# Experts' gate and up with the weights stationary, their biases as columns, the values' bias through Wo

## The chip, the cores and the metric

The kernel runs on one core of a Trainium2 chip. A core has a matrix engine (TensorE, PE below; its weight loads are listed as PEld), a vector engine (DVE), a scalar engine (ACT), a general engine (POOL), and SyncE (SP), which issues transfers. Each engine has its own instruction stream, and the streams meet at semaphores. The metric is the device time of one launch in microseconds.

## The reference

```
x = x + 0.5 * ffn(layernorm(x))      # 2048 tokens of 512
x = x + attn(layernorm(x))           # 4 sequences of 512, one head of 128
x = x + 0.5 * ffn(layernorm(x))      # same weights as the first

def ffn(xt):
    scores = softmax(xt @ router_w + router_b) + router_bias
    # the 2 best groups of 4 experts, then the 2 best experts in them: gate[token, expert]
    for e in range(16):
        h = silu(xt @ w1[e] + b1[e]) * (xt @ w2[e] + b2[e])      # 512 -> 128
        y += gate[:, e] * (h @ w3[e] + b3[e])                    # 128 -> 512
    return y + silu(xt @ sw1 + sb1) * (xt @ sw2 + sb2) @ sw3 + sb3

def attn(xt):
    q, k, v = split(xt @ Wqkv + bqkv)
    return softmax(q @ k.T * scale) @ v @ Wo + bo
```

## The kernel before

The program is written by hand, engine by engine: five functions under `nc.Block()`, one stream each, and named semaphores between them. No scheduler moves anything; an engine runs its stream in the written order.

A layer of experts works on blocks. Routing on DVE (`route_choose`, `route_slots`, `route_index`) sorts the 4096 pairs of token and expert by expert, pads each expert to whole blocks of 128, and leaves three tables: `gidx` (which token each row of a block is), `sidx` (where its result goes) and `eid` (the expert of each block). There are NB = 47 blocks in each of the two layers, always 47, the spare ones empty. Products are made of 16-bit halves: each operand is split into a high and a low part, and three products (high by high, high by low, low by high) give the sum.

For block b the steps are: POOL gathers 128 rows from memory (`gather`, L376); PE transposes them, four 128x128 products with the identity (`block_T`, L852); ACT copies the high part out (`block_copy_T`, L575), DVE makes the low part (`block_low`, L1223); PE computes gate and up (`block_gate_up`); ACT takes the silu of the gate (`block_act`, L569); DVE multiplies by up (`block_h`, L1211); PE transposes h (`block_h_T`, L882); DVE makes its two parts (`block_hT`, L1216, L1218); PE computes the down product (`block_down`, L890 for the bias and L641 for three products of 512 columns); DVE copies the result (`block_out`, L1232); POOL scatters it (`scatter`, L382). On PE one turn of the loop in `experts` is: gate and up of block b, the transpose of rows b + 2, the transpose of h of block b - 1, the down product of block b - 2.

In gate and up the tokens are stationary (128x128, loaded for each product) and the weights of gate and up move, 256 columns wide, at an address that depends on the expert: one product for the bias (L868), eight for high tokens by high and low weights (L871, L872), four for low tokens by high weights (L875). The expert's number comes from `eid` by `experts_of` (L857), which loads four numbers at a time into registers of PE's sequencer. For each product at such an address the program has one register instruction (ISA in the order, FUSED_REGOPS in the trace); L875 uses the addresses of L871 again. Where an instruction needs a second semaphore, a separate wait stands ahead of it in the stream (EVENT_SEMAPHORE in the trace). I call these two kinds, which PE's sequencer runs itself, sequencer operations.

The bias of gate and up is kept as three 16-bit parts that sum to it (`b12`), made once near the start by `bias_parts` on DVE (L1252 to L1265), ahead of `low_part("f0", 3, i)` for the last 512 tokens. The bias of the values in attention is in the same tile and added by one product for each 128 tokens (L780).

Weights are split into parts by ACT (L589) and DVE (L980) during the first 147 us, beside the routing.

Of the kernel before, what the change touches and what calls it, by code (L numbers as in the profile page):

```python
# [5 lines left out]
P = 128  # L6
# [7 lines left out]
E = 16  # L14
# [38 lines left out]
def macaron_kernel(nc, x_in, keep_in, once_in, rw_in, w12_in, w3_in, sw12_in, sw3_in, wqkv_in, wo_in, bo_in, out):  # L53
# [3 lines left out]
    with ExitStack() as ctx:  # L57
# [20 lines left out]
        b12 = sb("b12", [P, 2 * FI], BF16)  # L78
# [4 lines left out]
        sel_bv = sb("sel_bv", [P, P], BF16)  # L83
# [14 lines left out]
        s16 = sb("s16", [P, 16 * 6])  # L98

# [49 lines left out]
        e_h = ex1[:, 1792:2048].rearrange("p (s n) -> p s n", s=2)  # L149
        e_hT = work[:, 5632:5888].bitcast(F16).rearrange("p (s v n) -> p s v n", s=2, v=2)  # L150
# [49 lines left out]
        ehT_s, ehTc_s = sem("block_h_transposed"), sem("block_h_transposed_copied")  # L200
# [100 lines left out]
        def _(sp):  # L301
# [46 lines left out]
        def _(pool):  # L348
# [91 lines left out]
            pool.wait_ge(bo_in_s, 16)  # L440
# [15 lines left out]
        def _(act):  # L456
# [120 lines left out]
            def experts(l):  # L577
                for b in range(AHEAD - 1):
                    block_copy_T(l, b)
                for b in range(NB):  # L580
                    block_act(l, b)
                    if b + AHEAD - 1 < NB:
                        block_copy_T(l, b + AHEAD - 1)

# [45 lines left out]
        def _(pe):  # L630
# [131 lines left out]
            def qkv(g, n):  # L762
# [13 lines left out]
                for i in range(GT):  # L776
                    for c in range(KC):
                        ins = pe.matmul(bank[5][:, i * P:(i + 1) * P], src[:, c, i * P:(i + 1) * P], wqkv[:, c, 2 * HD:3 * HD],
                                        start=(c == 0), stop=False)
                    ins = pe.matmul(bank[5][:, i * P:(i + 1) * P], sel_bv[:, :], b12[:, 0:HD], start=False, stop=True)  # L780
# [80 lines left out]

            def block_gate_up(l, b, e):
                s, r = b % 2, b % AHEAD
# [3 lines left out]
                o = bank[3 + s][:, 0:2 * FI]  # L867
                pe.matmul(o, eoh[:, b:b + 1].to_broadcast([P, P]), b12[:, :], start=True, stop=False)  # L868
                weights = lambda c, v: w12p[:, c, bass.ds(e * (4 * FI) + v * 2 * FI, 2 * FI)]
                for c in range(KC):  # L870
                    pe.matmul(o, xgT[:, r, c, 0, :], weights(c, 0), start=False, stop=False)  # L871
                    pe.matmul(o, xgT[:, r, c, 0, :], weights(c, 1), start=False, stop=False)  # L872
                pe.wait_ge(glo_s, l * NB + b + 1)
                for c in range(KC):
                    ins = pe.matmul(o, xgT[:, r, c, 1, :], weights(c, 0), start=False, stop=(c == KC - 1))  # L875
                ins.then_inc(egu_s, 1)

            def block_h_T(l, b):
                pe.wait_ge(eh_s, l * NB + b + 1)
                if b:  # L880
                    pe.wait_ge(ehTc_s, l * NB + b)
                pe.transpose(bank[5][:, 0:P], e_h[:, b % 2, :], ident).then_inc(ehT_s, 1)  # L882

            def block_down(l, b, e):
                s = b % 2
                pe.wait_ge(ehTc_s, l * NB + b + 1)
# [4 lines left out]
                product(o, lambda v: e_hT[:, s, v, :], lambda v: w3p[:, bass.ds(e * (2 * D) + v * D, D)], False, True).then_inc(ed_s, 1)  # L891

            def experts(l):
# [5 lines left out]
                pe.wait_ge(eid_s, l + 1)  # L899
                ids = experts_of(0, 4)  # L900
                for b in range(NB + 2):
# [8 lines left out]
                    if 1 <= b <= NB:  # L910
                        block_h_T(l, b - 1)
# [11 lines left out]
            experts(0)  # L923
            for i in range(GT):
                fill("a", 0, i)
            pe.wait_ge(attw_s, 32)
# [11 lines left out]
        def _(ve):  # L938
# [245 lines left out]
            def route_index(l):  # L1184
# [20 lines left out]
                ve.tensor_copy(eid[0:1, EIDS:EIDS + NBP], eb[0:1, :])  # L1205
# [201 lines left out]
```

## Time and profile before

| | us |
|---|---|
| median of 3 runs | 676.37 (676.11 to 678.09) |
| the profiled execution | 674.91 |
| its span, first to last instruction | 672.6 |
| experts of the first layer, first product of block 0 to that of block 46 | 148.76 to 278.86 |
| experts of the second layer, the same | 499.41 to 628.40 |

The profiled execution took 2.3 us more than its span and 1.5 us less than the median of the runs. Times in the rows count from the start of the span. A matmul's duration in the trace is modelled and holds its way through the array; the pace of a run of matmuls is read from the distance of their starts.

### The profile page before, as it was taken

How to read it: one execution, taken by the hardware profiler on the slowest of the kernel's cores; microseconds unless marked ns; L12 is line 12 of the kernel's file. 1: busy time of each engine (PE TensorE's matmuls, PEld its weight loads, DVE VectorE, ACT ScalarE, POOL GpSimd, SP SyncE). 2: the span in 40 equal slices, each digit the busy share in tenths (PEclk: the TensorE clock that was granted, in tenths of full speed). 3: DMA queues.
4: the chain of work that ended last, by engine and by line, in shares of the span. 5: the costliest groups of instructions: out<-in, count | busy, mean ns of one | idle time of the engine just before them, and what ended most of it. 6: DMA issues, size and time to landing. Idle time of an engine off the chain costs nothing.

```text
span 672.6 us, 11100 instructions
## 1 busy us (share of the span) xinstructions
PE 552.5 (82%) x3678; PEld 368.9 (55%) x3716; DVE 487.7 (73%) x1009; ACT 230.5 (34%) x457; POOL 329.7 (49%) x296
## 2 busy tenths in 40 slices
PE   1485877849999999809879999989959999999970
PEld 1243333428777777504648566544347777777520
DVE  3888799976777777659887663749847777777588
ACT  1335765243333333103515343453323333333130
POOL 0363354765777776403140303054667677775360
PEclk9988998969999999957999999999979999999985
DMA  8875700044444521083200100110026454520099
GB/s 324 314 290 186 296 1 1 0 156 132 163 157 147 188 95 33 2 308 98 95 32 32 50 14 17 63 48 1 0 68 199 139 165 158 168 96 17 10 382 357
DMA packets 35554, 84.15 MB, mean 125 GB/s; under 512 B 8618, under 2 KB 8746, under 8 KB 34352
## 3 DMA queue, kind: packets, MB, share of 16 engines
q0 software_dynamic: 15040, 33.60, 15.3%
q1 hardware_dynamic: 13408, 37.13, 15.0%
q10 hardware_dynamic: 7056, 12.74, 5.0%
q8 instruction: 34, 0.56, 0.3%
q14 instruction: 16, 0.13, 0.1%
HBM read 61.92 MB, written 37.22 MB: 147 GB/s over the span
## 4 chain that ended last, share of the span: by engine, by line
PE 56%; DVE 27%; issue 6%; ACT 4%; DMA 3%; POOL 3%; ACTq 0%; another core or an unknown queue 0%; DVEq 0%; SPq 0%; POOLq 0%
PE bank L641 13%; PE bank L871 6%; PE bank L872 6%; PE bank L875 6%; PE bank L852 6%; DVE x L963 4%; DVE x L961 4%; DVE w L980 3%; DVE st L989 3%; PE bank L771 2%; PE bank L813 2%; PE bank L890 2%; PE bank L805 2%; PE bank L650 2%; PE bank L868 2%
## 5 line engine op out<-in xcount | busy, mean ns | idle before, releaser
L382 POOL DMA_INDIRECT y_d<-xT,sidx x94 | 95.3, 1014 | 58.5 <-DVE xT L1232 52.9
L376 POOL DMA_INDIRECT work<-xn_d,gidx x94 | 99.4, 1058 | 39.0 <-issue 25.7
L871 PE MATMUL bank<-w,xT 128*128 x376 | 89.1, 277 | 0.0
L872 PE MATMUL bank<-w,xT 128*128 x376 | 89.0, 276 | 0.0
L351 POOL TENSOR_TENSOR rstd<-veps,mhalf 128x4 f32<-128x4 f32 x12 | 13.5, 1121 | 144.8 <-DVE veps L998 144.8
L569 ACT ACTIVATE xT<-bank 128x128 f32<-128x128 f32 x94 | 26.1, 278 | 169.9 <-PE bank L875 169.9
L1211 DVE TENSOR_TENSOR xT<-xT,bank 128x128 f32<-128x128 f32 x94 | 27.0, 287 | 76.5 <-ACT xT L569 76.5
L641 PE MATMUL bank<-xT,sw 128*128 128x512 f16 x336 | 78.7, 393 | 4.4 <-ACT shared L494 2.2
L641 PE MATMUL bank<-w,work 128*128 x282 | 76.2, 379 | 1.6
L1223 DVE TENSOR_TENSOR xT<-bank,xT 128x512 f16<-128x512 f32 x94 | 63.8, 679 | 5.5 <-ACT xT L575 5.5
L852 PE MATMUL bank<-keep,work 128*128 128x128 f32 x376 | 58.5, 279 | 10.7 <-DMA work<-xn_d,gidx 10.7
L1232 DVE COPY xT<-bank 128x512 f32<-128x512 f32 x94 | 63.9, 680 | 0.9 <-PE bank L641 0.9
L575 ACT ACTIVATE xT<-bank 128x512 f16<-128x512 f32 x94 | 56.0, 597 | 15.8 <-PE bank L852 15.8
L641 PEld LDWEIGHTS bank<-xT,sw 128*128 128x128 f16 x336 | 33.1, 101 | 45.2 <-issue 7.4
L369 POOL TENSOR_TENSOR x<-x,work 128x512 f32<-128x512 f32 x32 | 46.5, 1466 | 22.9 <-ACT work L518 22.5
L875 PE MATMUL bank<-w,xT 128*128 x376 | 57.0, 275 | 0.0
L650 PE MATMUL bank<-keep,xn 128*128 128x128 f32 x144 | 24.9, 313 | 33.5 <-DVE xn L1014 33.3
L852 PEld LDWEIGHTS bank<-keep,work 128*128 128x128 f32 x376 | 45.1, 144 | 13.1 <-issue 6.3
L650 PEld LDWEIGHTS bank<-keep,xn 128*128 128x128 f32 x144 | 20.0, 161 | 46.5 <-DVE xn L1014 25.3
L871 PEld LDWEIGHTS bank<-w,xT 128*128 128x128 f16 x376 | 37.2, 99 | 14.2
L471 ACT ACTIVATE xT<-bank 128x512 f16<-128x512 f32 (+1 forms) x44 | 25.7, 597 | 52.0 <-PE bank L650 50.7
L980 DVE SCALAR_TENSOR_TENSOR w<-w 128x512 f16<-128x512 f32 x46 | 39.0, 866 | 6.0 <-ACT w L589 5.5
(181 smaller groups left out, 1102.8 us busy)
## 6 DMA issues: line engine op xcount, KB each, us to landing
xT<-y_d SPq DMA_DIRECT2D x16, 512.0 KB, 7.4
w<-w_in SPq DMA_DIRECT2D x7, 1024.0 KB, 6.4
xn_d<-xn ACTq DMA_DIRECT2D x20, 256.0 KB, 2.0
work<-y_d SPq DMA_DIRECT2D x10, 512.0 KB, 7.5
x<-x_in SPq DMA_DIRECT2D x4, 1024.0 KB, 12.9
out<-x ACTq DMA_DIRECT2D x16, 256.0 KB, 5.6
w<-w_in SPq DMA_DIRECT2D x1, 3584.0 KB, 11.6
xn_d<-work ACTq DMA_DIRECT2D x12, 256.0 KB, 2.2
```

The costliest lines, as they stand in the source:

```text
L376: pool.indirect_dma_start(xg[:, s, :], None, xn_d[l][:, :], bass.IndirectOffsetOnAxis(ap=gidx[:, b:b + 1], axis=0), bounds_check=last_toke ...
L382: pool.indirect_dma_start(y_d[l][:, :], bass.IndirectOffsetOnAxis(ap=sidx[:, b:b + 1], axis=0), yo[:, s, :], None, bounds_check=last_resul ...
L575: nc.scalar.activation(xgT[:, b % AHEAD, :, 0, :], bank[b % 2][:, :].rearrange("p (c n) -> p c n", c=KC), ACT.Copy).then_inc(gTc_s, 1)
L641: ins = pe.matmul(o, lhs(l_part), rhs(r_part), start=start and l_part + r_part == 0, stop=stop and l_part == 1)
L650: ins = pe.transpose(bank[k % 2][:, c * P:(c + 1) * P], xn_slots[XN_AT[LN_AT[kind, g, i]]][:, c * P:(c + 1) * P], ident)
L852: ins = pe.transpose(bank[s][:, c * P:(c + 1) * P], xg[:, r, c * P:(c + 1) * P], ident)
L871: pe.matmul(o, xgT[:, r, c, 0, :], weights(c, 0), start=False, stop=False)
L872: pe.matmul(o, xgT[:, r, c, 0, :], weights(c, 1), start=False, stop=False)
L875: ins = pe.matmul(o, xgT[:, r, c, 1, :], weights(c, 0), start=False, stop=(c == KC - 1))
L980: ve.scalar_tensor_tensor(out=low, in0=w, scalar=WS, in1=high, op0=ALU.mult, op1=ALU.subtract).then_inc(wlo_s, 1)
L1223: ve.tensor_tensor(xgT[:, r, :, 1, :], bank[b % 2][:, :].rearrange("p (c n) -> p c n", c=KC), xgT[:, r, :, 0, :], ALU.subtract).then_inc(g ...
L1232: ve.tensor_copy(yo[:, r, :], bank[6 + b % 2][:, :]).then_inc(yo_s, 1)
```

## The change

Four parts.

1. Gate and up are exchanged: the weights are stationary (128x128, gate and up apart) and the tokens move, 128 columns. So h comes out transposed, and its transpose on PE goes. There are 24 products of 128 columns in place of 12 of 256 and the bias.
2. The biases of gate and up become columns, one for each block, made once a layer by two products (`block_biases`) of the experts' biases with a one-hot of the blocks' experts; ACT copies them to `hb`. The gate's is the bias of the silu activation, the up's is added in DVE's multiplication. DVE writes h to the third quarter of the same bank, ACT makes its high part and DVE its low part. Banks 3 to 5 take turns, and `e_hT` has four slots.
3. `bias_parts` and the tile for the value bias go from DVE's stream near the start.
4. The values' bias goes through `Wo` once: one product after the first layer's experts, added to `bo` by DVE before `combine`. The sixteen products in attention go. POOL waits for that sum in place of the load of `bo`.

The diff, without declarations of semaphores and tiles:

```diff
@@ SyncE, among the first loads
+            sp.dma_start(eb12[:, :], once_in[0:E, S_B12:S_B12 + 2 * FI]).then_inc(eb_s, 16)
@@ POOL, after experts(0)
-            pool.wait_ge(bo_in_s, 16)
+            pool.wait_ge(bva_s, 1)
@@ ACT
+            def block_biases(l):
+                act.wait_ge(hbp_s, l + 1)
+                for n, scale in ((0, 1.0), (1, WS)):
+                    nc.scalar.activation(hb[:, n, :], bank[2][:, n * NBP:(n + 1) * NBP], ACT.Copy, scale=scale).then_inc(hb_s, 1)
             def block_act(l, b):
-                nc.scalar.activation(e_silu[:, s, :], bank[3 + s][:, 0:FI], ACT.Silu, scale=1.0 / WS).then_inc(esilu_s, 1)
+                if b >= 2:
+                    act.wait_ge(eh_s, l * NB + b - 1)
+                else:
+                    act.wait_ge(hb_s, 2 * (l + 1))
+                nc.scalar.activation(e_silu[:, s, :], bank[3 + b % 3][:, 0:P], ACT.Silu, bias=hb[:, 0, b:b + 1],
+                                     scale=1.0 / WS).then_inc(esilu_s, 1)
+            def block_h_high(l, b):
+                act.wait_ge(eh_s, l * NB + b + 1)
+                if b >= HSLOTS:
+                    act.wait_ge(ed_s, l * NB + b - HSLOTS + 1)
+                nc.scalar.activation(e_hT[b % HSLOTS][:, 0, :], bank[3 + b % 3][:, 2 * P:3 * P], ACT.Copy).then_inc(ehhi_s, 1)
@@ PE
-                    ins = pe.matmul(bank[5][:, i * P:(i + 1) * P], sel_bv[:, :], b12[:, 0:HD], start=False, stop=True)
+            def block_biases(l):
+                if l == 0:
+                    pe.wait_ge(eb_s, 16)
+                pe.wait_ge(eid_s, l + 1)
+                for n in range(2):
+                    ins = pe.matmul(bank[2][:, n * NBP:(n + 1) * NBP], eb12[:, n * FI:(n + 1) * FI], eohf[:, :], start=True, stop=True)
+                ins.then_inc(hbp_s, 1)
             def block_gate_up(l, b, e):
-                if b >= 2:
-                    pe.wait_ge(eh_s, l * NB + b - 1)
-                pe.matmul(o, eoh[:, b:b + 1].to_broadcast([P, P]), b12[:, :], start=True, stop=False)
-                    pe.matmul(o, xgT[:, r, c, 0, :], weights(c, 0), start=False, stop=False)
-                    pe.matmul(o, xgT[:, r, c, 0, :], weights(c, 1), start=False, stop=False)
+                if b >= 3:
+                    pe.wait_ge(ehlo_s, l * NB + b - 2)
+                for n in range(2):
+                    for c in range(KC):
+                        pe.matmul(o[n], weights(n, c, 0), xgT[:, r, c, 0, :], start=(c == 0), stop=False)
+                        pe.matmul(o[n], weights(n, c, 1), xgT[:, r, c, 0, :], start=False, stop=False)
+                    if n == 0:
+                        pe.wait_ge(glo_s, l * NB + b + 1)
+                    for c in range(KC):
+                        ins = pe.matmul(o[n], weights(n, c, 0), low[c], start=False, stop=(c == KC - 1))
-            def block_h_T(l, b):
-                pe.transpose(bank[5][:, 0:P], e_h[:, b % 2, :], ident).then_inc(ehT_s, 1)
@@ PE, after experts(0)
+            pe.wait_ge(attw_s, 32)
+            pe.matmul(bank[2][:, :], keep[:, C_BQKV + 2:C_BQKV + 3].to_broadcast([P, P]), wo, start=True, stop=True).then_inc(bv_s, 1)
@@ DVE
+                ve.tensor_scalar(eohf[:, :], eb[0:E, :], keep[0:E, C_EMOD:C_EMOD + 1], None, ALU.is_equal)
             def block_h(l, b):
-                ve.tensor_tensor(e_h[:, s, :], e_silu[:, s, :], bank[3 + s][:, FI:2 * FI], ALU.mult).then_inc(eh_s, 1)
+                ve.scalar_tensor_tensor(out=o[:, 2 * P:3 * P], in0=o[:, P:2 * P], scalar=hb[:, 1, b:b + 1], in1=e_silu[:, b % 2, :],
+                                        op0=ALU.add, op1=ALU.mult).then_inc(eh_s, 1)
-            def block_hT(l, b):        # a cast and a subtraction from bank 5
+            def block_h_low(l, b):     # the subtraction alone, after block_low(l, b + AHEAD - 1)
@@ DVE, near the start
-            def bias_parts(dst, col, n, mask, scratch):
-            ve.tensor_copy(sel_bv[:, :], once(S_SELV, P))
-            settle(bias_parts(b12[:, :], S_B12, 2 * FI, C_MASK, (1792, 1920)))
@@ DVE, after experts(0)
+            ve.wait_ge(bo_in_s, 16)
+            ve.wait_ge(bv_s, 1)
+            ve.tensor_tensor(bo[:, :], bank[2][:, :], bo[:, :], ALU.add).then_inc(bva_s, 1)
```

On PE, in the middle of a layer of experts, from the end of gate and up of one block to the start of the next, this stood before (`w` is a tile of weights, `eoh` the one-hot of the blocks' experts, `keep` holds the identity):

```order
L875 MATMUL bank<-w,xT 128x256 x3
L852 MATMUL bank<-keep,work 128x128 [waits block_low_parts,gathered1]
L852 MATMUL bank<-keep,work 128x128 x3
L882 MATMUL bank<-keep,xT 128x128 [waits block_h_transposed_copied,block_h]
L890 MATMUL bank<-b,eoh 128x512 [waits block_h_transposed_copied]
L641 ISA
L641 MATMUL bank<-w,work 128x512
L641 ISA
L641 MATMUL bank<-w,work 128x512 x2
L868 MATMUL bank<-b,eoh 128x256 [waits block_h,block_transposed_copied]
L871 ISA
L871 MATMUL bank<-w,xT 128x256
```

and this stands there now (L906 and L907 are the new L871 and L872, L911 the new L875, L876 the new L852, L920 and L666 the new L890 and L641):

```order
L911 MATMUL bank<-xT,w 128x128 x4
L876 MATMUL bank<-keep,work 128x128 [waits block_low_parts,gathered1]
L876 MATMUL bank<-keep,work 128x128 x3
L920 MATMUL bank<-b,eoh 128x512 [waits block_h_low_parts]
L666 ISA
L666 MATMUL bank<-w,work 128x512
L666 ISA
L666 MATMUL bank<-w,work 128x512 x2
L906 ISA [waits block_h_low_parts,block_transposed_copied]
L906 MATMUL bank<-xT,w 128x128
L907 ISA
L907 MATMUL bank<-xT,w 128x128
```

A product at an expert's address still has its register instruction, and there are sixteen such products in a block's gate and up in place of eight; L868 and L882 are gone.

On DVE, near the start, between the constants and the low parts of the last 512 tokens, this stood before:

```order
L1301 CAST sel_bv<-work 128x128
L1302 MEMSET ones 128x128
L1258 CAST work<-work 128x256
L1259 TENSOR_TENSOR work<-work 128x256 [waits vector_step]
L1260 CAST work<-work 128x256 [waits vector_step]
L1261 TENSOR_TENSOR work<-work 128x256 [waits vector_step]
L1262 TENSOR_SCALAR work<-work,keep 128x256 [waits vector_step]
L1263 SCALAR_TENSOR_TENSOR work<-work,keep 128x256 [waits vector_step]
L1264 SCALAR_TENSOR_TENSOR work<-work,keep 128x256 [waits vector_step]
L1265 CAST b<-work 128x256 [waits vector_step]
L971 TENSOR_TENSOR xT<-bank,xT 128x4x128 [waits transposed_copied,vector_step]
```

and this stands there now (L1000 is the new L971, L1009 the new L980):

```order
L1315 CAST tri<-work 128x128
L1316 MEMSET ones 128x128
L1000 TENSOR_TENSOR xT<-bank,xT 128x4x128 [waits transposed_copied]
L1009 SCALAR_TENSOR_TENSOR w<-w 128x2x256 [waits weights_high_parts,w12_loaded1]
L1009 SCALAR_TENSOR_TENSOR w<-w 128x2x256 [waits weights_high_parts]
L1000 TENSOR_TENSOR xT<-bank,xT 128x4x128 [waits transposed_copied]
```

The nine rows that made the parts of the bias and the tile for the value bias are gone, and the low parts come right behind the constants.

## Rows read from the trace of the kernel before

**Rows 1.** Busy time by stage: stretch, its length, busy us, granted clock, DMA

```profile
185.00:240.00 55.00, 54.69 (x422) 42.73 (x427) 39.41 (x99) 17.26 (x40) 39.86 (x40) 1.00 0.47 157
...
300.00:340.00 40.00, 33.94 (x154) 21.80 (x155) 33.12 (x70) 14.11 (x28) 9.59 (x8) 0.87 0.32 106
```

**Rows 2.** PE in order of time, one block: start us, us, what

```profile
200.10 0.27 PE L868 MATMUL bank<-b,eoh 128*128 128x256 bf16 x1
...
201.08 0.60 PE L875 MATMUL bank<-w,xT 128*128 x4
201.52 0.60 PE L852 MATMUL bank<-keep,work 128*128 128x128 f32 x4
...
202.06 0.38 PE L890 MATMUL bank<-b,eoh 128*128 128x512 bf16 x1
202.28 0.81 PE L641 MATMUL bank<-w,work 128*128 x3
202.93 0.27 PE L868 MATMUL bank<-b,eoh 128*128 128x256 bf16 x1
```

**Rows 3.** L857, then L850, 165 to 168.2 us: ns min/median/max, first and last start

```profile
L857 PEldq TENSOR_LOAD <-eid x1: 1004/1004/1004, 165.2 to 165.2; - x1
...
L850 PEldq EVENT_SEMAPHORE  x2: 51/51/51, 166.3 to 168.1; - x2
```

**Rows 4.** Register operations of L871, then L872, 148.6 to 149.7 us

```profile
L871 PEldq FUSED_REGOPS  x4: 46/46/46, 148.8 to 149.5; - x4
...
L872 PEldq FUSED_REGOPS  x4: 46/46/46, 148.9 to 149.7; - x4
```

**Rows 5.** PE in order of time, the first block at the lower clock

```profile
149.14 0.42 PE L872 MATMUL bank<-w,xT 128*128 x1
149.35 0.42 PE L871 MATMUL bank<-w,xT 128*128 x1
```

**Rows 6.** Busy time by stage, two stretches ahead of the first layer's experts

```profile
62.00:68.00 6.00, 5.56 (x31) 2.83 (x32) 4.64 (x9) 3.46 (x6) 1.26 (x1) 0.50 0.18 69
...
100.00:147.00 47.00, 31.31 (x187) 14.82 (x187) 44.24 (x64) 21.79 (x38) 30.05 (x21) 0.89 0.13 45
```

**Rows 7.** POOL in order of time, one block

```profile
200.03 1.03 POOL L376 DMA_INDIRECT work<-xn_d,gidx  x1 [0.30 <-issue]
201.53 1.02 POOL L382 DMA_INDIRECT y_d<-xT,sidx  x1 [0.48 <-DVE xT L1232]
```

**Rows 8.** L881, then L850, the waits of one block from 202.5 to 205.2 us

```profile
L881 PEldq EVENT_SEMAPHORE  x1: 51/51/51, 202.9 to 202.9; - x1
...
L850 PEldq EVENT_SEMAPHORE  x1: 51/51/51, 204.8 to 204.8; - x1
```

**Rows 9.** All engines in order of time, the end of the first layer's experts

```profile
280.48 0.28 ACT L569 ACTIVATE xT<-bank 128x128 f32<-128x128 f32 x1 [2.12 <-PE bank L875]
...
281.74 0.30 PE L882 MATMUL bank<-keep,xT 128*128 128x128 f32 x1 [0.33 <-DVE work L1218]
...
283.85 0.69 DVE L1232 COPY xT<-bank 128x512 f32<-128x512 f32 x1 [0.21 <-PE bank L641]
...
290.91 0.75 DVE L961 SCALAR_TENSOR_TENSOR x<-shared,gates,x 128x512 f32<-128x512 f32 x1 [6.37 <-DMA shared<-y_d]
```

**Rows 10.** DVE in order of time, near the start

```profile
56.26 0.22 DVE L1301 CAST sel_bv<-work 128x128 bf16<-128x128 f32 x1
...
61.69 0.69 DVE L971 TENSOR_TENSOR xT<-bank,xT 128x512 f16<-128x512 f32 x1
...
71.70 0.41 DVE L1102 SCALAR_TENSOR_TENSOR work<-bank,keep 128x256 f32<-128x256 f32 x1
```

**Rows 11.** ACT in order of time, the same stretch

```profile
57.07 0.60 ACT L471 ACTIVATE xT<-bank 128x512 f16<-128x512 f32 x1 [0.21 <-issue]
```

**Rows 12.** PE in order of time, the same stretch

```profile
62.44 0.26 PE L663 MATMUL bank<-rw,xT 128*128 128x32 f16 x3 [4.48 <-DVE xT L971]
```

**Rows 13.** PE's weight loads in order of time, the routing table

```profile
130.57 0.47 PEld L758 LDWEIGHTS bank<-work 128*128 128x128 f16 x16 [2.97 <-DVE work L1182]
```

More of the change, by code:

```diff
@@ L148, in macaron_kernel @@
         e_silu = ex1[:, 1536:1792].rearrange("p (s n) -> p s n", s=2)
-        e_h = ex1[:, 1792:2048].rearrange("p (s n) -> p s n", s=2)
-        e_hT = work[:, 5632:5888].bitcast(F16).rearrange("p (s v n) -> p s v n", s=2, v=2)
+        HSLOTS = 4
+        e_hT = [a.bitcast(F16)[:, n * 2 * P:(n + 1) * 2 * P].rearrange("p (v n) -> p v n", v=2)
+                for a in (work[:, 5632:5888], ex1[:, 1792:2048]) for n in range(2)]
         xn_slots = [xn[:, n, :] for n in range(2)] + [work[:, 2048 + n * D:2048 + (n + 1) * D] for n in range(6)]
@@ L778, in qkv @@
                         ins = pe.matmul(bank[5][:, i * P:(i + 1) * P], src[:, c, i * P:(i + 1) * P], wqkv[:, c, 2 * HD:3 * HD],
-                                        start=(c == 0), stop=False)
-                    ins = pe.matmul(bank[5][:, i * P:(i + 1) * P], sel_bv[:, :], b12[:, 0:HD], start=False, stop=True)
+                                        start=(c == 0), stop=(c == KC - 1))
                 ins.then_inc(qkv_s, 1)
@@ new lines, in block_gate_up @@
+                o = [bank[3 + b % 3][:, n * P:(n + 1) * P] for n in range(2)]
+                weights = lambda n, c, v: w12p[:, c, bass.ds(e * (4 * FI) + v * 2 * FI + n * FI, FI)]
+                low = [xgT[:, r, c, 1, :] for c in range(KC)]
+                for n in range(2):
[6 more added lines that the diff above has]
+                        ins = pe.matmul(o[n], weights(n, c, 0), low[c], start=False, stop=(c == KC - 1))
@@ L890, in block_down @@
                 pe.matmul(o, eoh[:, b:b + 1].to_broadcast([P, P]), b3[:, :], start=True, stop=False)
-                product(o, lambda v: e_hT[:, s, v, :], lambda v: w3p[:, bass.ds(e * (2 * D) + v * D, D)], False, True).then_inc(ed_s, 1)
+                product(o, lambda v: e_hT[b % HSLOTS][:, v, :], lambda v: w3p[:, bass.ds(e * (2 * D) + v * D, D)], False, True).then_inc(ed_s, 1)
             def experts(l):
@@ L1250, in _ @@
             once = lambda c, n: work[:, c:c + n]
-            def bias_parts(dst, col, n, mask, scratch):
-                raw = once(col, n)
-                hi, mid = (work[:, c:c + n // 2].bitcast(BF16) for c in scratch)
-                acc = work[:, 1280:1280 + n]
-                m = [keep[:, mask + k:mask + k + 1] for k in range(3)]
-                settle(ve.tensor_copy(hi, raw))
-                settle(ve.tensor_tensor(raw, raw, hi, ALU.subtract))
-                settle(ve.tensor_copy(mid, raw))
-                settle(ve.tensor_tensor(raw, raw, mid, ALU.subtract))
-                settle(ve.tensor_scalar(acc, hi, m[0], None, ALU.mult))
-                settle(ve.scalar_tensor_tensor(out=acc, in0=mid, scalar=m[1], in1=acc, op0=ALU.mult, op1=ALU.add))
-                settle(ve.scalar_tensor_tensor(out=acc, in0=raw, scalar=m[2], in1=acc, op0=ALU.mult, op1=ALU.add))
-                return ve.tensor_copy(dst, acc)
             low_part("f0", 0, 0)
```

41 lines of the change are left out of this document (16 added, 25 removed).

## The prediction

> **What bounds the kernel now.** I read the busy times by stage first, since the change sits in two stages alone. In the middle of a layer of experts [rows 1] PE is busy 54.69 of 55 us at the full granted clock (1.00, 2.4 GHz), while DVE has 39 and POOL 40: there PE decides. PE in order of time over one block [rows 2] shows how: the first product of a block starts at 200.10, that of the next at 202.93, so a block takes 2.83 us, and its pieces stand without a gap: gate and up with their bias from 200.10 to 201.52 (13 products of 256 columns, 0.11 each), four transposes and that of h to 202.06 (0.11 each), then four products of 512 columns to 202.93 (0.22 each). Ninety-four blocks at this pace are 266 of 673 us.
>
> The trace also shows PE's sequencer, which runs the register instructions and separate waits itself. The reader is to see its pace. After a load of expert numbers, when it is late and waits for nothing, one turn of its loop runs from the wait L850 at 166.3 to the next at 168.1 [rows 3]. In that turn stand 14 sequencer operations: 8 register instructions of gate and up, 2 of the down product, and 4 waits (L881, L888, L866, L850). That is 1.8 / 14 = 0.13 us each, though one lasts only 46 to 51 ns. It is not PE's array that holds them back: in the first block eight register instructions of L871 and L872 take 7 steps in 0.9 us [rows 4], again 0.13, while the products start 0.21 apart [rows 5]. In most blocks the sequencer so needs some 1.8 of 2.83 us, is ahead, and waits.
>
> Ahead of the first layer's experts DVE decides: 44.24 of 47 us busy from 100 to 147 [rows 6].
>
> **The change, part by part.**
>
> *PE's array, a block.* 24 products of 128 columns: half of 0.11 is 0.055 each, 1.32 us; it was 12 x 0.11 = 1.32 as well. The bias (0.11) and the transpose of h (0.11) go. Left: 1.32 + 0.44 + 0.86 = 2.62 us, an estimate from [rows 2]. That is 0.21 under 2.83. POOL would then be nearly level: gather and scatter are 1.03 + 1.02 and at least 0.30 of issue ahead of each [rows 7], 2.65 us.
>
> *PE's sequencer, a block.* The order shows what the columns do not: each product at an expert's address has its register instruction, and the halved products are twice as many. 16 + 2 register instructions and 3 waits make 21 operations, at 0.13 us 2.73 us. Every fourth block loads expert numbers, and from that load to the next operation pass 166.3 - 165.2 = 1.1 us [rows 3]; before, the sequencer's lead hid it. Twelve loads in 47 blocks are 0.28 us a block. Sum: 3.01 us. This is more than the array's 2.62, so what is late next is the sequencer, and the array starves within gate and up. I expect 3.01 in place of 2.83: 0.18 us for each of the 86 blocks that now run at 2.83 (43 a layer; the first two and the last of a layer have less in them), 15.5 us, and 0.3 a layer for those others, 0.6.
>
> The pace is the term on which all hangs. From below: the four operations of L871 in [rows 4] alone give 0.7 / 6 = 0.117, and 2.74 us a block, 7.7 us less than now over 86. From above: in a block where the sequencer is far ahead, 13 operations take from 202.9 to 204.8 [rows 8], 0.146, and 3.35 us, 45 us more. I take 0.13, the pace of a whole turn without a wait. That a load at a register's address costs the sequencer what a product at one does, no row shows; I take it as equal.
>
> Here the Trainium skill speaks against me. Its page "Runtime: NRT & Kernel Launch", section "Instruction fetch mechanics", has a floor of some 20 cycles for an instruction in the sequencer. Worked out as an estimate with that page alone, 21 operations would be under 0.4 us, the loads 0.28, and the array would decide. The trace does not agree: its 0.13 us is several times that. What this would make of the time is the first rival.
>
> *Latencies.* ACT gets a copy of h, 128 columns wide like its silu, which needs 0.28 [rows 9]; DVE loses a cast of that width. Down of block b stands two turns, some 6 us, behind its gate and up; silu, product, copy and subtraction, all of that width, are some 1.2 us and four handoffs. PE's new waits (the low part of h of two or three blocks before) are met long before; behind them stands all of PE's stream, so if one were late each us would be lost whole. At a layer's end no such cover is left, but the transpose, 0.30 [rows 9], drops out of the chain (the cast only changes its engine): 0.3 us off for each layer.
>
> *The bias parts near the start.* DVE has the work from 56.26 (L1301) to 61.69, where the first low part of the last tokens follows [rows 10]: 5.4 us. That low part waited for DVE alone, since ACT's copy ended at 57.07 + 0.60 = 57.67 [rows 11]; PE stood idle 4.48 us for it [rows 12], and its clock was 0.50 (1.2 GHz) from 62 to 68 [rows 6]. Routing starts at 71.70 [rows 10], and from 100 to 147 DVE is nearly full [rows 6], so what is won here should arrive at the experts. Bounds: 4.0 us (61.69 less 57.67) and 7 (with 2.5 for the products that would keep the full clock). I take 5.0, near DVE's own 5.4.
>
> *Attention.* Sixteen products of 128 columns go. At 0.055 each that is 0.9 us if PE decides there, at most 1.8, at least nothing. I take 0.9.
>
> *At nothing.* The product of the value bias with `Wo` and DVE's addition stand where DVE waits from 284.5 (283.85 + 0.69) to 290.91 for results from memory [rows 9]; a copy of DVE's of that size takes 0.69 and four passes of 512 columns on PE 0.9, so 1.6 us is the price if that cover went. POOL's new wait stands ahead of work that needs those results. The two small products, ACT's two copies and DVE's one-hot at a layer's start stand beside gathers, at most 1 us a layer if not. The load of the biases, 16 rows, passes SyncE's queue ahead of x for tokens that are needed later.
>
> Sum, against the profiled execution (674.9 us, which is its span and 2.3): + 15.5 + 0.6 - 0.6 - 5.0 - 0.9 = + 9.6, so 684.5. The runs' median is 1.5 us higher than that execution; I leave it there: 684.
>
> **The rivals.**
>
> *The sequencer keeps up, and the kernel gets faster.* If 0.13 us is not a pace but only how long the operations took while there was time (or the profiler's own cost), the array and POOL decide from the first steady block on: 2.65 us, 0.18 less for 86 blocks, - 15.5, and - 6.5 from the other parts: 653. It decides once the pace is under (2.65 - 0.28) / 21 = 0.113 us. For it: an operation lasts 46 ns, and nothing in the kernel before was late for the sequencer. Against: the same 0.13 in two places, one with the array at half its pace. 20%. This is the case that the Trainium skill's floor stands for.
>
> *The weight loads aren't hidden.* Each product of 128 columns needs its own load, and if the load sets a floor between 0.055 and the 0.11 of a 256-column product, the array is the bound. At 0.08 gate and up take 1.94 and a block 3.24 us: 0.41 x 86 - 5.9 = + 29, 704. At 0.11 it would be 3.94 and 764. Against it: 16 loads of other weights, each with a product of 48 columns, stand within 0.47 us [rows 13], 0.03 each. 6%. The Trainium skill's page "TensorE: Matmul & The Clock Gate", section "Back-to-back issue gap", has 81 ns for a load and a product of 128 columns in a sustained run, which by itself gives this rival's 704; the trace has no such run, and its loads are faster than that asks.
>
> *The clock falls.* An array with pauses in each block may lose it: from 300 to 340 us, where PE pauses too, the granted clock is 0.87 [rows 1], a quarter of the time at 1.2 GHz. But the pauses there are long, and a block's would be short. A quarter of the blocks at twice 2.62 would give 50 us more than the forecast: 734. 4%.
>
> **How the numbers follow.** Forecast 68%, with 676 to 702 as its own range (a pace of 0.125 to 0.14); sequencer keeps up 20%, loads not hidden 6%, clock 4%, other 2%. A change under 0.3%, 2 us, is about what measurement can't tell from none; the forecast falls within that at a pace near 0.125, for 7%, and below it for 3%. Faster: 20 + 3 = 23%; the same: 7%; slower: the rest, 70%. The range goes from 652, just past the middle of the first rival, to 708, past the second.
>
> **What would show it.** Right: blocks start some 3.0 us apart, more where numbers were loaded; PE is idle in short pieces within gate and up, the register instructions stand 0.12 to 0.13 apart, and PE is busy well under 99% in that stage at clock 1.00; routing starts near 66, the first block near 144. Wrong: blocks 2.65 apart (the first rival), products of gate and up evenly 0.08 apart with the sequencer waiting (the second), a granted clock under 0.95 in the stage (the third), or the experts of the first layer not starting earlier.

## The result and the profile after

The kernel after takes 687.45 us (median of 4 runs, 684.84 to 690.17), the kernel before beside it 676.24 (4 runs, 675.51 to 678.09): ratio 1.0178, 95% interval 1.0154 to 1.0201. It is slower, by 11.2 us between these medians and 12 by the ratio. The profiled execution took 687.05 us with a span of 684.6, 12.0 longer than the span of before.

| stretch of the span, us | before | after | difference |
| --- | --- | --- | --- |
| start to the first block's first product | 148.76 | 145.03 | -3.73 |
| first layer, block 0 to block 46 | 130.10 | 136.76 | +6.66 |
| to the second layer's first product | 220.55 | 221.59 | +1.04 |
| second layer, block 0 to block 46 | 128.99 | 136.75 | +7.76 |
| to the end | 44.18 | 44.47 | +0.29 |

The first, third and last rows differ by 1 to 2 us from trace to trace even where the streams are the same: the first block's first product stands at 146.95 us in e5_before_more and at 148.94 in p2_value_bias (below), which up to there are the kernel before, and the third row is 220.72 in p3_parts_back, which there is the kernel after. What the layers lose is far more than that.

Busy time by stage, as in [rows 1], of the kernel after:

```profile
185.00:240.00 55.00, 51.31 (x584) 40.81 (x581) 33.23 (x73) 20.50 (x55) 37.04 (x37) 1.00 0.48 152
```

In the middle of the experts PE, which had 54.69 of 55 us [rows 1], now has 51.31, at the same full clock; DVE (33) and POOL (37) are further from their limit than before. So PE pauses, and it does not wait for another engine: the trace puts all of its idle time in this stretch, 3.7 us in five pauses, down to "issue", that is, to nothing but its own instructions. PE in order of time shows where (answering to [rows 2]; L906, L907 and L911 are gate and up, L876 the transposes, L920 and L666 the down product):

```profile
187.32 0.22 PE L907 MATMUL bank<-xT,w 128*128 128x128 f16 x1
187.42 0.23 PE L906 MATMUL bank<-xT,w 128*128 128x128 f16 x1
187.55 0.23 PE L907 MATMUL bank<-xT,w 128*128 128x128 f16 x1
187.61 0.39 PE L911 MATMUL bank<-xT,w 128*128 128x128 f16 x4
188.73 0.63 PE L876 MATMUL bank<-keep,work 128*128 128x128 f32 x4 [0.73 <-issue]
189.19 0.38 PE L920 MATMUL bank<-b,eoh 128*128 128x512 bf16 x1
189.41 0.81 PE L666 MATMUL bank<-w,work 128*128 x3
190.06 0.22 PE L906 MATMUL bank<-xT,w 128*128 128x128 f16 x1
190.11 0.22 PE L907 MATMUL bank<-xT,w 128*128 128x128 f16 x1
190.17 0.22 PE L906 MATMUL bank<-xT,w 128*128 128x128 f16 x1
...
192.84 0.22 PE L906 MATMUL bank<-xT,w 128*128 128x128 f16 x1
```

Where work is queued (190.06 on) products start 0.056 us apart. Towards the end of gate and up they come 0.10 to 0.13 apart (187.32, 187.42, 187.55): nothing is queued any more. Ahead of the transposes PE idles 0.73 us for "issue". The sequencer's rows, answering to [rows 3] and [rows 4]:

```profile
L881 PEldq TENSOR_LOAD <-eid x1: 997/997/997, 187.6 to 187.6; - x1
...
L874 PEldq EVENT_SEMAPHORE  x1: 51/51/51, 188.6 to 188.6; - x1
...
L906 PEldq FUSED_REGOPS  x4: 46/46/46, 189.2 to 190.0; - x4
L907 PEldq FUSED_REGOPS  x3: 46/46/46, 189.4 to 189.9; - x3
```

The load of numbers holds it from 187.6 to the wait at 188.6, and seven register instructions of the next gate and up take six steps from 189.2 to 190.0, 0.124 each by the unrounded starts; in [rows 4] it was 0.13. From one block's first product to the next's pass 3.4 to 4.0 us where a load stands between them, and 2.65 to 3.0 elsewhere. The mean follows from the first products of the third block and of the last but one, 43 steps:

```profile
150.69 0.22 PE L906 MATMUL bank<-xT,w 128*128 128x128 f16 x1
...
279.59 0.22 PE L906 MATMUL bank<-xT,w 128*128 128x128 f16 x1
```

128.90 / 43 = 3.00 us, against 2.83.

Near the start, answering to [rows 10] (DVE), then ACT [rows 11]:

```profile
55.93 0.17 DVE L1316 MEMSET ones<- 128x128 bf16 x1
58.99 0.69 DVE L1000 TENSOR_TENSOR xT<-bank,xT 128x512 f16<-128x512 f32 x1 [2.90 <-ACT xT L476]
...
68.24 0.41 DVE L1131 SCALAR_TENSOR_TENSOR work<-bank,keep 128x256 f32<-128x256 f32 x1
```

```profile
58.36 0.60 ACT L476 ACTIVATE xT<-bank 128x512 f16<-128x512 f32 x1 [0.21 <-issue]
```

DVE now waits 2.90 us for ACT's copy, so routing starts 3.5 us earlier than in [rows 10], not 5. ACT's copy came later than before (58.36 for 57.07) because PE's products ahead of it did: the granted clock from 53.5 to 56.8 us was 1.00 before and is 0.53 now (nearly all of it at 1.2 GHz). The stage in the kernel before, then in the kernel after:

```profile
53.50:56.80 3.30, 3.25 (x18) 1.80 (x18) 3.23 (x11) 0.54 (x1) 0.95 (x1) 1.00 0.71 288
```

```profile
53.50:56.80 3.30, 3.30 (x10) 1.22 (x9) 2.56 (x9) 0.00 (x0) 0.56 (x1) 0.53 0.69 278
```

That this drop comes from the change isn't shown: p4_before_fewer, whose streams are those of the kernel before up to there, has it too (0.50 from 54.4 to 57.6).

At the first layer's experts, the steps in which DVE makes the low parts of the last weights, and PE's load of the first four numbers, in the kernel before:

```profile
144.82 2.66 DVE L980 SCALAR_TENSOR_TENSOR w<-xn,w 128x512 f16<-128x512 f32 x2
```

```profile
L857 PEldq TENSOR_LOAD <-eid x1: 1189/1189/1189, 147.5 to 147.5; - x1
```

The same in the kernel after, and PE's products behind them:

```profile
140.96 2.66 DVE L1009 SCALAR_TENSOR_TENSOR w<-xn,w 128x512 f16<-128x512 f32 x2
```

```profile
L881 PEldq TENSOR_LOAD <-eid x1: 1187/1187/1187, 143.7 to 143.7; - x1
```

```profile
143.67 1.08 PE L892 MATMUL bank<-eohf,eb 16*128 16x48 f32 x4 [5.09 <-DVE w L1009]
145.03 0.29 PE L906 MATMUL bank<-xT,w 128*128 128x128 f16 x1 [0.27 <-issue]
```

DVE's last weights are ready 3.9 us earlier (143.6 for 147.5). Behind them both kernels load four numbers, 1.19 us, ahead of the first gate and up product. The new bias products (L892) run beside this load: from DVE's end to the first gate and up product pass 1.41 us, 1.29 before. So they cost 0.1 us here.

In the second layer it is otherwise. The last transposes and the first product of the block, in the kernel before, then in the kernel after:

```profile
498.34 1.11 PE L852 MATMUL bank<-keep,work 128*128 128x128 f32 x4 [1.21 <-DMA work<-xn_d,gidx]
499.41 0.37 PE L868 MATMUL bank<-b,eoh 128*128 128x256 bf16 x1
```

```profile
501.31 1.12 PE L876 MATMUL bank<-keep,work 128*128 128x128 f32 x4 [1.30 <-DMA work<-xn_d,gidx]
502.36 1.09 PE L892 MATMUL bank<-eohf,eb 16*128 16x48 f32 x4
503.38 0.29 PE L906 MATMUL bank<-xT,w 128*128 128x128 f16 x1
```

Here the load runs beside the transposes in both kernels (498.3 and 501.3), and the bias products stand alone behind them: 2.07 us from the transposes to the first gate and up product in place of 1.07, so they cost 1.0 us.

### The profile page after: what moved, and what is told of

Read it like the earlier page. It is cut to its first block, busy times and chain, and to the rows that moved or that the text cites. A ratio compares the mean times of both kernels' runs of the same rounds, so it can differ in the third digit from the quotient of the medians.

```text
span 684.6 us, 13842 instructions
## 1 busy us (share of the span) xinstructions
PE 555.4 (81%) x4650; PEld 373.9 (55%) x4650; DVE 467.6 (68%) x909; ACT 255.5 (37%) x555; POOL 333.8 (49%) x296
## 4 chain that ended last, share of the span: by engine, by line
PE 61%; DVE 22%; issue 7%; ACT 3%; DMA 3%; POOL 3%; ACTq 0%; DVEq 0%; SPq 0%; POOLq 0%
PE bank L666 15%; PE bank L907 7%; PE bank L906 7%; PE bank L876 7%; PE bank L911 6%; DVE x L992 4%; DVE x L990 3%; DVE w L1009 3%; PE bank L920 3%; DVE st L1018 2%; PE bank L796 2%; PE bank L837 2%; PE bank L829 2%; PE bank L803 2%; PE bank L675 2%
## 5 line engine op out<-in xcount | busy, mean ns | idle before, releaser
L907 PE MATMUL bank<-xT,w 128*128 128x128 f16 x752 | 116.5, 223 | 0.1
L906 PE MATMUL bank<-xT,w 128*128 128x128 f16 x752 | 112.1, 222 | 0.3 <-issue 0.3
L584 ACT ACTIVATE xT<-bank,s 128x128 f32<-128x128 f32 x94 | 34.6, 368 | 145.3 <-PE bank L911 145.3
L666 PE MATMUL bank<-xT,sw 128*128 128x512 f16 x336 | 79.6, 396 | 4.3 <-DVE sw L1009 2.2
L907 PEld LDWEIGHTS bank<-xT,w 128*128 x752 | 74.2, 99 | 14.1 <-issue 0.2
L906 PEld LDWEIGHTS bank<-xT,w 128*128 x752 | 74.3, 99 | 12.9 <-issue 0.4
L876 PE MATMUL bank<-keep,work 128*128 128x128 f32 x376 | 59.5, 282 | 25.9 <-issue 14.6
L1242 DVE SCALAR_TENSOR_TENSOR bank<-bank,s,xT 128x128 f32<-128x128 f32 x94 | 33.7, 358 | 62.3 <-ACT xT L584 62.3
L911 PE MATMUL bank<-xT,w 128*128 128x128 f16 x752 | 73.7, 221 | 0.0
L374 POOL TENSOR_TENSOR x<-x,work 128x512 f32<-128x512 f32 x32 | 51.3, 1617 | 16.6 <-ACT work L523 16.3
L666 PEld LDWEIGHTS bank<-xT,sw 128*128 128x128 f16 x336 | 33.3, 101 | 46.0 <-issue 8.8
L876 PEld LDWEIGHTS bank<-keep,work 128*128 128x128 f32 x376 | 40.8, 144 | 30.2 <-issue 27.7
L911 PEld LDWEIGHTS bank<-xT,w 128*128 x752 | 50.8, 99 | 0.0
L1009 DVE SCALAR_TENSOR_TENSOR w<-w 128x512 f16<-128x512 f32 x46 | 40.7, 902 | 7.5 <-ACT w L614 7.0
```

The source lines that it names most:

```text
L666: ins = pe.matmul(o, lhs(l_part), rhs(r_part), start=start and l_part + r_part == 0, stop=stop and l_part == 1)
L876: ins = pe.transpose(bank[s][:, c * P:(c + 1) * P], xg[:, r, c * P:(c + 1) * P], ident)
L906: pe.matmul(o[n], weights(n, c, 0), xgT[:, r, c, 0, :], start=(c == 0), stop=False)
L907: pe.matmul(o[n], weights(n, c, 1), xgT[:, r, c, 0, :], start=False, stop=False)
L911: ins = pe.matmul(o[n], weights(n, c, 0), low[c], start=False, stop=(c == KC - 1))
L1009: ve.scalar_tensor_tensor(out=low, in0=w, scalar=WS, in1=high, op0=ALU.mult, op1=ALU.subtract).then_inc(wlo_s, 1)
```

## The experiments

The theory: PE's sequencer sets the block, at 0.124 us for each operation of its own, and 1 us for each load of four numbers. The rivals: products with 128 stationary columns go no faster; weights at an address in a register load slowly; the chain of ACT and DVE, or POOL's gathers, pace the block. All runs are against the kernel before on the same chip, in whose runs its median lay between 675.0 and 675.2 us.

**Fixed addresses** (e1_fixed).

```diff
-                ids = experts_of(0, 4)
...
-                        block_gate_up(l, b, ids[b])
-                    if b % 4 == 2 and b + 2 < NB:
-                        ids += experts_of(b + 2, min(4, NB - b - 2))
+                        block_gate_up(l, b, 0)
...
-                        block_down(l, b - 2, ids[b - 2])
+                        block_down(l, b - 2, 0)
```

> The kernel after, with expert 0's weights for all blocks: the addresses are constants, so the blocks have no register instructions and no number loads (what it computes is another matter than the reference: all tokens go to expert 0). Theory (the sequencer of TensorE sets the block: 21 operations of its own at 0.124 us, and a number load of 1.0 us in each fourth block, against 2.65 us of products): block 2.65 us in place of 3.00, 94 steps, so 687 - 33 = 654 us (650 to 660). Rival 1 (a product with 128 stationary columns, its weight load included, goes no faster than this): block stays at 3.0, 685 to 689 us. Rival 2 (the chain silu, gate, high part, low part, or the gathers, paces the block): also 685 to 689 us.

Measured: 657.93 us, ratio 0.974 (0.971 to 0.978). The stage of the middle, and the first products of two blocks:

```profile
185.00:240.00 55.00, 54.48 (x659) 44.97 (x666) 38.34 (x84) 23.48 (x62) 42.29 (x42) 1.00 0.50 162
```

```profile
200.50 0.22 PE L906 MATMUL bank<-xT,w 128*128 128x128 f16 x1
...
203.15 0.22 PE L906 MATMUL bank<-xT,w 128*128 128x128 f16 x1
```

2.65 us a block, all blocks alike, PE full: the product shape, the other engines' chain and the gathers all go at that pace, so the first and third of the rivals above fall. (That it is 658 and not 654 is the expectation's own slip: it took 94 steps; the 86 steady ones give 687 - 30 = 657.)

**The same addresses in fewer instructions** (e2_fewer). Registers for all addresses of a block are filled together, and the products name them:

```diff
+            def addresses(e):
+                first = w_at[0, 0, 0]
+                pe.reg_mul(first, e, 2 * 4 * FI)
+                pe.reg_add(first, first, W12_AT)
+                for (n, c, part), at in w_at.items():
+                    if n + c + part:
+                        pe.reg_add(at, first, 2 * (c * E * 4 * FI + part * 2 * FI + n * FI))
...
-                        pe.matmul(o[n], weights(n, c, 0), xgT[:, r, c, 0, :], start=(c == 0), stop=False)
+                        times(n, c, 0, xgT[:, r, c, 0, :], start=(c == 0), stop=False)
```

> The kernel after with the same addresses worked out in fewer instructions: per block three register instructions for the sixteen addresses of gate and up and one for the two of down, in place of 18, ahead of the products; number loads stay, all values are the same. Theory (number of sequencer operations): some 4 + 5 operations, 1.1 us, and the number load, still under the 2.65 us of products: block 2.65 to 2.75 us, 654 to 664 us. If it is not the number of instructions but the number of register steps in them (20 in place of 54), the sequencer has 0.9 to 1.3 us and the time is the same. Rival (weights whose address stands in a register load slowly, whoever worked it out): block stays at 3.0, 685 to 689 us, though the fixed addresses bring the time down.

Measured: 664.0 us, ratio 0.983 (0.978 to 0.987). Three blocks of four take 2.65 us; the fourth, with the load, 3.1 to 3.2 in the first layer, where most loads take 1.3 us, and mostly 2.9 in the second, where most take 1.0. The stage, the load of numbers, and what stands behind it:

```profile
185.00:240.00 55.00, 53.14 (x630) 43.44 (x640) 36.77 (x80) 22.46 (x60) 40.82 (x40) 1.00 0.50 159
```

```profile
L881 PEldq TENSOR_LOAD <-eid x1: 1307/1307/1307, 183.6 to 183.6; - x1
```

```profile
185.09 0.63 PE L876 MATMUL bank<-keep,work 128*128 128x128 f32 x4 [0.33 <-issue]
```

The addresses still come out of registers, so the second rival falls too: it is the number of instructions. The load is what is left. By the trace's start times a packed instruction (six register steps in one) takes the sequencer 0.13 us, and one of the kernel after, with three steps, 0.124: so nearly all of the cost is the instruction's, not that of the steps in it.

**Eight register instructions more** (e4_more) in the kernel after, and **four more in the kernel before** (e5_before_more): each low product works out its own address. In the kernel after:

```diff
-                        ins = pe.matmul(o[n], weights(n, c, 0), low[c], start=False, stop=(c == KC - 1))
+                        at = own_address(low_at[n * KC + c], e, c * E * 4 * FI + n * FI)
+                        ins = register_product(o[n], w12p[:, c, 0:FI], low[c], 1, at, weights(n, c, 0), False, c == KC - 1)
```

> The kernel after, where each of the eight low products of a block works out its address anew (one register instruction more each) in place of using the high product's: eight sequencer operations more per block, the same products and values. Theory: 8 x 0.124 = 0.99 us more per block, all of it seen, since the sequencer is what sets the block: 94 x 0.99 = 93, 780 us (765 to 785). Rivals (pace of the products; waits on the other engines): 687 us, or under 700.

> The kernel before, where each of the four low products of gate and up works out its address anew: four sequencer operations more per block, the same products and values. Theory: some 15 operations become 19, 2.4 us with a quarter of a number load 2.6 us, under the 2.83 us of products: 676 us as before (674 to 680). Rival (each register instruction holds up the products by its own length, whatever stands ahead of them): 94 x 4 x 0.124 = 47 us more, 723 us.

Measured: 779.19 us, ratio 1.154 (1.150 to 1.158), for the first; 674.86, ratio 1.000 (0.999 to 1.002), for the second. The same stage in the one and in the other:

```profile
185.00:240.00 55.00, 50.63 (x428) 37.49 (x435) 24.68 (x54) 15.87 (x42) 28.26 (x28) 1.00 0.35 108
```

```profile
185.00:240.00 55.00, 54.69 (x426) 43.12 (x430) 39.10 (x97) 16.63 (x38) 39.71 (x40) 1.00 0.51 159
```

The block of after grows from 3.00 to 4.01 us, 0.126 for each instruction added. Before, whose block has 14 sequencer operations and so some slack, four more change nothing: 2.83 as it was.

**Fewer instructions in the kernel before** (p4_before_fewer), by the same edit as in e2_fewer.

> The kernel before with the addresses of gate, up and down worked out in three register instructions per block in place of ten, as e2_fewer does it in the kernel after; same values. Theory (before, the products set the block, 2.83 us, and the sequencer has time to spare): 675 us, no change (ratio 0.998 to 1.002). Rival (fewer register instructions are worth the same 0.25 us per block in any order of the operands, since they disturb the products): 675 - 94 x 0.25 = 651 us.

Measured: 676.69 us against 675.2, ratio 1.002 (1.000 to 1.004); the block stays at 2.83 us. Before, the sequencer was not the limit of the steady blocks. (That this run is 1.5 us longer, just clear of its interval, comes from outside those blocks.)

**One number per block** (e6_one_number), on top of e2_fewer.

```diff
-                    if b % 4 == 2 and b + 2 < NB:
-                        ids += experts_of(b + 2, min(4, NB - b - 2))
+                    if b + 2 < NB:
+                        ids += experts_of(b + 2, 1)
```

> The kernel with fewer register instructions (e2_fewer), and one expert number loaded per block in place of four in each fourth block; same values. In e2_fewer the load of four holds the sequencer 1.0 to 1.3 us and the block with it takes 3.09 to 3.18 us in place of 2.65; loads of three take 0.77, so one should take some 0.3 us, which is less than the lead that the sequencer has in each block. Theory (a load costs the sequencer's time alone, and what its lead covers is free): all blocks 2.65 us, 664 - 22 x 0.47 = 654 us (651 to 657). Rival (each load drains the products in flight, whatever its length): 0.47 us in each block, 664 + 72 x 0.47 = 698 us.

Measured: 657.7 us, ratio 0.973 (0.970 to 0.976). All blocks 2.65 us; a load of one takes 0.3 us and is hidden:

```profile
L881 PEldq TENSOR_LOAD <-eid x21: 296/303/315, 185.6 to 238.5; - x21
```

The rival falls. The time is just over the expected range, which ends at 657: in e2_fewer's second layer the blocks lost less to their loads (mean 2.72 us a block) than in the first (2.76), from which the 0.47 was taken.

**Bias products and first numbers ahead of the transposes** (e7_biases_first), on top of that.

```diff
+                block_biases(l)
+                ids = experts_of(0, 2)
                 pe.wait_ge(index_s, l + 1)
...
-                block_biases(l)
-                ids = experts_of(0, 2)
```

> As e6_one_number, with the two bias products and the first number load put ahead of the first blocks' transposes, where TensorE waits for gathered tokens; same values. In the kernel after the bias products start 1.36 us (first layer) and 1.02 us (second layer) before the first gate and up product, and nothing else runs there. Theory: 2.4 us less than e6_one_number, some 651 to 652 us. Rival (the bias columns' copies on ScalarE or the first low parts set the first block anyway): the same as e6_one_number, within 0.5 us.

The expectation misreads the first layer: in those 1.36 us the load of numbers runs too, as shown above. Measured: 653.55 us, ratio 0.968 (0.965 to 0.971), 4.1 less than e6_one_number with intervals that just overlap. PE ahead of the two layers' first blocks (L917 is every expert product):

```profile
134.69 0.64 PE L892 MATMUL bank<-eohf,eb 16*128 16x48 f32 x4
137.00 0.63 PE L876 MATMUL bank<-keep,work 128*128 128x128 f32 x4 [1.67 <-DMA work<-xn_d,gidx]
...
144.37 1.89 PE L917 MATMUL bank<-xT,w 128*128 128x128 f16 x16 [5.51 <-DVE w L1045]
...
482.78 1.08 PE L892 MATMUL bank<-eohf,eb 16*128 16x48 f32 x4 [5.19 <-DVE eoh L1272]
...
485.70 1.12 PE L876 MATMUL bank<-keep,work 128*128 128x128 f32 x4 [0.79 <-DMA work<-xn_d,gidx]
486.61 1.70 PE L917 MATMUL bank<-xT,w 128*128 128x128 f16 x14
```

The products stand where PE waits for gathers. In the first layer the first block follows DVE's last weights by 0.44 us in place of 1.28 in e6_one_number, in the second the last transposes by 0.91 in place of 2.06: 2.0 us in all, the first layer's number load included, which also left that path. That is near the expected 2.4; the rest of the 4.1 isn't traced to anything, and the two profiled executions differ by less (spans of 655.5 and 653.8). This version is faster than both kernels, 3.2% under before.

**The start alone.** The kernel before without the split of the biases (p1_no_bias_parts), and the kernel after with it back (p3_parts_back):

```diff
-            settle(bias_parts(b12[:, :], S_B12, 2 * FI, C_MASK, (1792, 1920)))
+            settle(ve.tensor_copy(b12[:, :], once(S_B12, 2 * FI)))
```

> The kernel before, where VectorE makes the gate and up biases' operand by one copy in place of the eight steps of splitting (it leaves out the split and its masks, so the biases of gate, up and values are three times in it, unscaled). Theory: VectorE's work up to the first expert block is the path, so what it saves there is the gain of the start, as in the kernel after, where TensorE's first instruction of the expert stage came 5.1 us earlier: 676 - 4.9 = 671 us (670 to 672.5). Rival 1 (ScalarE's copy of the last transposes, for which VectorE then waits, keeps a part): 672.6 us, since routing came 3.5 us earlier. Rival 2 (the weights' loads set the start): 676 us.

> The kernel after, with the eight steps on VectorE that it left out (the biases' split and masks) put back at their old place, into a tile that nobody reads; same values otherwise. Theory (those steps are on the path up to the first expert block, with their own length and the waits between them): routing 3.5 us later, as before, the first instruction of the expert stage on TensorE 3.5 to 5.1 us later, and the same at the end: ratio to the kernel before 1.023 to 1.025, 691 us. Rival (where VectorE's and GpSimd's work meet decides, and the eight steps are worth only what the kernel before without them gained, 1.4 us): 1.020, 688.5 us.

Measured: 673.62 us, ratio 0.998 (0.996 to 1.000), and 690.8, ratio 1.023 (1.019 to 1.026). So the split is worth 1.4 us by the first, and 3.2 by the second (1.0226 against 1.0178, with intervals that overlap). In both traces the first gate and up product moved by 2.8 to 2.9 us. The whole change moved it by 3.7, and the trace shows one reason: DVE's routing steps ahead of the first block, in p1_no_bias_parts, then GpSimd's work beside them, then DVE's in the kernel after:

```profile
128.33 1.89 DVE L1202 TENSOR_TENSOR work<-keep,s 128x768 f32<-128x768 f32 x1
...
131.25 1.48 DVE L1204 TENSOR_SCALAR work<-work 128x48 f32<-128x48 f32 x1
```

```profile
128.26 1.16 POOL L360 TENSOR_TENSOR shared<-shared 128x512 f16<-128x512 f32 x1 [0.74 <-ACT shared L486]
...
131.40 1.28 POOL L369 TENSOR_TENSOR x<-x,work 128x512 f32<-128x512 f32 x1
```

```profile
126.98 1.11 DVE L1222 TENSOR_TENSOR work<-work 128x48 f32<-128x48 f32 x1
...
128.57 0.96 DVE L1231 TENSOR_TENSOR work<-keep,s 128x768 f32<-128x768 f32 x1
...
130.55 0.19 DVE L1233 TENSOR_SCALAR work<-work 128x48 f32<-128x48 f32 x1
```

L1202 and L1204 take 1.89 and 1.48 us where they fall beside POOL's steps, while the same steps in the kernel after (L1231, L1233) take 0.96 and 0.19: 2.2 us. The kernel after has a long step of its own there, 1.11 us (L1222) where p1_no_bias_parts has 0.20, so 1.3 us are left between the two. The first run's interval (672.5 to 674.7) just holds its first rival (672.6) and neither its theory (671) nor its second rival (676); the second run's holds both its theory and its rival. So the size of the split stays open between 1.4 and 3.2 us. Where the two engines meet also differs without any edit to them: p3_parts_back and p4_before_fewer have the same two long steps, the kernel before has neither, and DVE's last weights are ready 1.3 us earlier in p4_before_fewer than in the kernel before, with the same streams up to there.

**The values' bias alone** (p2_value_bias): the kernel before, in which

```diff
-                    ins = pe.matmul(bank[5][:, i * P:(i + 1) * P], sel_bv[:, :], b12[:, 0:HD], start=False, stop=True)
...
+            pe.matmul(bank[2][:, :], keep[:, C_BQKV + 2:C_BQKV + 3].to_broadcast([P, P]), wo, start=True, stop=True).then_inc(bv_s, 1)
```

> The kernel before with the values' bias alone taken through Wo once (one product and one addition between the layers) in place of 16 small products in the attention stage; same values. Theory from the kernel after, where the stretch between the layers kept its length up to the second layer's bias products: what the 16 products give back (some 0.9 us) goes into VectorE's waits or is eaten by the new product (2 x 0.59 us): 676 us, between 675 and 677. Rival (the attention stage is TensorE's throughout): 675.1 us or less, no more than that.

Measured: 674.38 us, ratio 0.9991 (0.9974 to 1.0007). That holds both a gain of 0.9 us and none; it stays open.

## Why the prediction was right, and where it was off

*The steady block* was the term on which all hung, and it came out: 3.01 us forecast, 3.00 measured, by the mechanism forecast. That it came out to 0.01 is luck, since two errors of the sum cancel. The sequencer's pace was read at 0.13 us from a turn without a wait [rows 3]; alone it is 0.124, and the plain sum with it (21 x 0.124 + 0.28 = 2.88) would have been 0.12 too short. Against that, the sequencer stands still some 0.15 us more in each block ahead of the wait L874 (0.28 from 191.12 to 191.40 in the block shown); for what, the trace doesn't show. The array was put at 2.62, and e1_fixed shows 2.65. That a load at a register's address costs the sequencer what a product at one does, which no row of before showed, is borne out by the 0.124 of L906 and L907, and by e4_more.

*The first rival* (the sequencer keeps up, 653) is dead for this kernel, but comes near another: with the instructions packed and the loads spread, e7_biases_first takes 653.55. The floor of the Trainium skill's page "Runtime: NRT & Kernel Launch", section "Instruction fetch mechanics", is not what decides here: from one register instruction or wait to the next, where they stand back to back, pass 0.10 to 0.14 us in every kernel run, mostly 0.124, which is several times its 20 cycles.

*The second rival* (weight loads not hidden, 704) is dead: products with a load each start 0.056 us apart, and blocks of them go at 2.65 us. The 81 ns of the Trainium skill's "TensorE: Matmul & The Clock Gate", section "Back-to-back issue gap", is not what this run of 24 shows. *The third* (the clock) as well: 1.00 in the stage, through pauses of 0.7 us.

*The first and last blocks* were put at + 0.6; with them the two layers were to lose 16.1 us and lost 14.4. The 86 steady blocks alone lost 14.5, so the others cost nothing.

*The start* was put at - 5.0, and DVE's last weights came 3.9 us earlier. The forecast's lower bound, 4.0, was wrong itself: it took ACT's copy to end at 57.67 as before, but ACT was later (58.36 + 0.60), so routing won 3.5. The split alone is worth 1.4 to 3.2 us by p1_no_bias_parts and p3_parts_back; for the rest the traces show only where DVE and POOL met.

*At nothing* failed in one step: "The two small products ... stand beside gathers, at most 1 us a layer if not". They stood behind the transposes. In the first layer the load of numbers hid them but for 0.1 us; in the second nothing did, and they cost 1.0. e7_biases_first won this back by moving them.

*Attention* was put at - 0.9. Of the + 1.04 between the layers 1.0 are the bias products, so the rest of that stretch is at zero in this trace: either the 16 products gave nothing back, or the new one (two passes of 0.59 us) took it, or it is lost in the 0.9 us by which p3_parts_back differs there from the kernel after. p2_value_bias can't tell. The product of the values' bias did find its cover: DVE waits 5.77 us for results after it.

```profile
287.99 0.69 DVE L1333 TENSOR_TENSOR bo<-bank,bo 128x512 f32<-128x512 f32 x1 [0.24 <-PE bank L953]
294.45 0.75 DVE L990 SCALAR_TENSOR_TENSOR x<-shared,gates,x 128x512 f32<-128x512 f32 x1 [5.77 <-DMA shared<-y_d]
```

*The tails*, 0.3 off for each layer, can't be seen: the last stretch is 0.29 longer.

*The sum* was + 9.6 and the profiled execution gave + 12.1, but its terms were further off than that and partly cancelled: the layers lost 1.7 us less than forecast, the start won 1.1 less, the bias products cost 1.1, and attention and the tails gave 1.8 less.

## What to carry to other kernels

Count what an engine's sequencer has to run itself, beside what its array has to do: halving the products' width leaves the array's time as it was and doubles the instructions that make addresses. When the count times the pace comes near the array's time, pack the address steps into few instructions, and spread register loads so that each is shorter than the sequencer's lead over the array. And put small preparatory products where the engine waits, not behind it.

## What the runs showed of the hardware

A register instruction on PE costs 0.11 to 0.13 us of its sequencer, mostly 0.124, whether three register steps are packed into it (the kernel after, e4_more) or six (e2_fewer). A load of one number takes 0.30 us, of two 0.54 and 0.72, of three 0.77, of four 1.0 to 1.4. A VectorE step of 48 columns took 1.48 in place of 0.19 us beside a GpSimd addition of 1.28, and ended with it; the Trainium skill's page "SBUF — State Buffer", section "Who interferes with whom", has a lock on a port that the two share, and this trace agrees, in that the steps end within 0.1 us of each other (132.73 and 132.68). Which of the two held the lock isn't shown.
